# Third layer of a recommendation tower as a weighted sum on VectorE, with fewer waits of VectorE for issued gathers

### Which function is being tuned?

```python
e = jnp.stack([tbl_0[ids[:, 0]], ..., tbl_25[ids[:, 25]]], axis=1)      # [512, 26, 128]
combined = jnp.concatenate([dense_features[:, None, :], e], axis=1)    # [512, 27, 128]
interactions = jnp.einsum('bfd,bgd->bfg', combined, combined)
iu, ju = jnp.triu_indices(27, k=1)
z = jnp.concatenate([dense_features, interactions[:, iu, ju]], axis=1)
h = jnp.concatenate([z, r_dense_features], axis=1)                     # 607 columns
h = jnp.maximum(h @ W_top1 + b_top1, 0.0)                              # 512
h = jnp.maximum(h @ W_top2 + b_top2, 0.0)                              # 256
y = h @ W_top3                                                         # 1
```

### What does the change do?

The second layer is computed with the samples on the partitions: for each of the four chunks of `h1` one matmul of 256 columns, with `h1` as the weights, adds into `ps_mlp`. VectorE adds the bias (`y_bias`), and one further instruction takes the maximum with zero, multiplies by the third layer's weights and sums along the row into `y_sb` (`y_sum`). The third layer's matmuls and ScalarE's half of the second evacuation are gone. Biases and weights of these layers are loaded replicated over the partitions. `y` is stored once for each tile, one number from each partition. The second layer no longer uses `ps_zt`, and TensorE's order of work is changed in the last three tiles. The permutation of the samples moves from the last copy to `zt_evacuate`, `dense_t` is kept in plain order, and `feat` has 27 places for each sample where it had 32. All of VectorE's waits for issued gathers after the tenth are taken out, and GpSimd signals only the first ten.

```diff
-PACED = 27
+PACED = 10
...
-        dense_t = dense_sb.rearrange("d t (s q) -> d t s q", s=S)
+        dense_t = dense_sb
...
-        feat = sb("feat", [P, TILES, Q, S, FP])
+        feat = sb("feat", [P, TILES, Q, S, F])
...
-        w3_sb = sb("w3_sb", [P, M2])
+        w3_rep = sb("w3_rep", [P, P, M2])
         b1_sb = sb("b1_sb", [P, M1])
-        b2_sb = sb("b2_sb", [P, M2])
+        b2_rep = sb("b2_rep", [P, P, M2])
...
-        y_sb = ids_rep[0:1, 0, 0, :]
+        y_sb = sb("y_sb", [P, TILES])
...
-            sp.dma_start(w3_sb[:, :], w3).then_inc(w23_landed, 16)
-            sp.dma_start(b2_sb[:, :], b2).then_inc(w23_landed, 16)
-            sp.wait_ge(y_out, TILES)
-            sp.dma_start(y.rearrange("b o -> o b"), y_sb[:, :]).then_inc(y_stored, 16)
-            sp.wait_ge(y_stored, 16)
+            sp.dma_start(w3_rep[:, :, :].rearrange("b p m -> b (p m)"),
+                         w3.rearrange("p m -> (p m)").partition_broadcast(P)).then_inc(w23_landed, 16)
+            sp.dma_start(b2_rep[:, :, :].rearrange("b p m -> b (p m)"),
+                         b2.rearrange("p m -> (p m)").partition_broadcast(P)).then_inc(w23_landed, 16)
+            for t in range(TILES):
+                sp.wait_ge(y_out, t + 1)
+                sp.dma_start(y[t * P:(t + 1) * P, :], y_sb[:, t:t + 1]).then_inc(y_stored, 16)
+            sp.wait_ge(y_stored, 16 * TILES)
...
-                nc.scalar.activation(dense_t[:, :, :, :].rearrange("d t s q -> d t q s"),
-                                     ps_dense.rearrange("d (t q s) -> d t q s", t=TILES, s=S), ACT.Copy).then_inc(dense_out, 1)
+                nc.scalar.activation(dense_t[:, :, :], ps_dense.rearrange("d (t b) -> d t b", b=P), ACT.Copy).then_inc(dense_out, 1)
...
-            def h2_first_half(t):
-                act.wait_ge(h2a_done, t + 1)
-                if t == 0:
-                    act.wait_ge(w23_landed, 48)
-                nc.scalar.activation(h2[:, 0, :], ps_mlp[:, 0:P], ACT.Relu, bias=b2_sb[:, 0:1]).then_inc(h2a_out, 1)
...
             def zt_evacuate(t):
                 dve.wait_ge(zt_done, t + 1)
                 for a, b in ((0, 1), (1, PAIR_CHUNKS)):
-                    nc.vector.tensor_copy(pairsT[:, a:b, :], ps_zt[0:PC, a * P:b * P]
-                                          .rearrange("p (c b) -> p c b", b=P)).then_inc(zt_out, 1)
+
+                    nc.vector.tensor_copy(pairsT[:, a:b, :].rearrange("p c (q s) -> p c s q", s=S),
+                                          ps_zt[0:PC, a * P:b * P].rearrange("p (c s q) -> p c s q", c=b - a, s=S)
+                                          ).then_inc(zt_out, 1)
...
-            def h2_second_half(t):
-                dve.wait_ge(h2b_done, t + 1)
+            def y_bias(t):
+
+                dve.wait_ge(layer2_done, t + 1)
                 if t == 0:
                     dve.wait_ge(w23_landed, 48)
-                nc.vector.tensor_scalar(h2[:, 1, :], ps_zt[:, 0:P], b2_sb[:, 1:2], 0.0,
-                                        ALU.add, ALU.max).then_inc(h2b_out, 1)
-
-            def y_evacuate(t):
-                dve.wait_ge(y_done, t + 1)
-
-                nc.vector.tensor_copy(y_sb[0:1, t * P:(t + 1) * P].rearrange("o (q s) -> o s q", s=S),
-                                      ps_mlp[0:1, 0:P].rearrange("o (s q) -> o s q", s=S)).then_inc(y_out, 1)
+                else:
+                    dve.wait_ge(y_out, t)
+                nc.vector.tensor_tensor(h2[:, :, :], ps_mlp[:, 0:H2].rearrange("b (m p) -> b m p", m=M2),
+                                        b2_rep[:, :, :].rearrange("b p m -> b m p"), ALU.add).then_inc(h2_out, 1)
+
+            def y_sum(t):
+
+                dve.wait_ge(h2_out, t + 1)
+                nc.vector.scalar_tensor_tensor(h2[:, :, :], h2[:, :, :], 0.0, w3_rep[:, :, :].rearrange("b p m -> b m p"),
+                                               ALU.max, ALU.mult, accum_out=y_sb[:, t:t + 1]).then_inc(y_out, 1)
...
             one_hots(1, 6, 8)
             let_gathers_in(10)
             low_part(3, 0)
-            let_gathers_in(11)
             one_hots(2, 0, 1)
             low_part(4, 0)
-            let_gathers_in(12)
             one_hots(2, 1, 3)
-            let_gathers_in(13)
...
             h1_second_half(0)
-            h2_second_half(0)
-            y_evacuate(0)
+            y_bias(0)
             zt_evacuate(1)
+            y_sum(0)
             h1_second_half(1)
             turn(2)
             pack_diagonals(2)
-            h2_second_half(1)
-            y_evacuate(1)
+            y_bias(1)
             zt_evacuate(2)
+            y_sum(1)
             h1_second_half(2)
-            h2_second_half(2)
             turn(3)
             pack_diagonals(3)
+            y_bias(2)
             zt_evacuate(3)
-            y_evacuate(2)
+            y_sum(2)
             h1_second_half(3)
-            h2_second_half(3)
-            y_evacuate(3)
+            y_bias(3)
+            y_sum(3)
...
-                    pe.wait_ge(h2b_out, t)
+                    pe.wait_ge(h1b_out, t * M1 // 2)
...
-                    pe.wait_ge(y_out, t)
+                    pe.wait_ge(h2_out, t)
...
-            def layer2(t, m0=0, m1=M2):
+            def layer2(t, c0=0, c1=M1):
+
                 if t == 0:
                     pe.wait_ge(w23_landed, 48)
-                if m0 == 0:
+                if c0 == 0:
                     pe.wait_ge(h1a_out, t + 1)
                     if t == TILES - 1:
-                        pe.wait_ge(y_out, t)
-                for m in range(m0, m1):
-                    for c in range(M1):
-                        if m == 0 and c >= M1 // 2:
-
-                            pe.wait_ge(h1b_out, t * M1 // 2 + c - M1 // 2 + 1)
-                        last = nc.tensor.matmul((ps_mlp, ps_zt)[m][:, 0:P], w2_sb[:, c, m * P:(m + 1) * P],
-                                                h1[:, c, :], start=(c == 0), stop=(c == M1 - 1))
-                    last.then_inc((h2a_done, h2b_done)[m], 1)
-
-            def layer3(t):
-                for c in range(M2):
-                    pe.wait_ge((h2a_out, h2b_out)[c], t + 1)
-                    last = nc.tensor.matmul(ps_mlp[0:1, 0:P], w3_sb[:, c:c + 1], h2[:, c, :],
-                                            start=(c == 0), stop=(c == M2 - 1))
-                last.then_inc(y_done, 1)
...
             layer2(0)
             gram_products(2, 0)
             unit_transpose(12)
-            layer3(0)
             zt_transpose(1)
             gram_products(2, 1)
             unit_transpose(13)
             layer1_first_half(1)
-            layer1_second_half(1)
             unit_transpose(14)
             gram_products(2, 2)
-            layer2(1, 0, 1)
+            layer1_second_half(1)
             gram_products(2, 3)
-            layer2(1, 1, 2)
-            layer3(1)
+            layer2(1)
             unit_transpose(15)
+            unit_transpose(16)
             zt_transpose(2)
-            unit_transpose(16)
             layer1_first_half(2)
             unit_transpose(17)
             gram_products(3, 0)
-            layer1_second_half(2)
             unit_transpose(18)
             gram_products(3, 1)
-            layer2(2, 0, 1)
+            layer1_second_half(2)
             unit_transpose(19)
             unit_transpose(20)
             gram_products(3, 2)
-            layer2(2, 1, 2)
+            layer2(2, 0, 2)
             gram_products(3, 3)
+            layer2(2, 2, 4)
             last_layer1_dense(range(M1))
             zt_transpose(3)
-            layer3(2)
             last_layer1_pairs()
             layer2(3)
-            layer3(3)
 
 
 # ---- launch: one core; the host only lays data out ----
```

More of the change, by code:

```diff
@@ L219, in tower @@
         h1a_done, h1b_done, h1a_out, h1b_out = sem("h1a_done"), sem("h1b_done"), sem("h1a_out"), sem("h1b_out")
-        h2a_done, h2b_done, h2a_out, h2b_out = sem("h2a_done"), sem("h2b_done"), sem("h2a_out"), sem("h2b_out")
+        layer2_done, h2_out = sem("layer2_done"), sem("h2_out")
         gathers_issued = sem("gathers_issued")
-        y_done, y_out, y_stored = sem("y_done"), sem("y_out"), sem("y_stored")
+        y_out, y_stored = sem("y_out"), sem("y_stored")
         def slot_of_all_rows(slot, b0, b1):
@@ L509, in _ @@
             unit_evacuate(11)
-            h2_first_half(0)
             unit_evacuate(12)
@@ L514, in _ @@
             unit_evacuate(14)
-            h2_first_half(1)
             pack_tile(2)
@@ L521, in _ @@
             unit_evacuate(18)
-            h2_first_half(2)
             unit_evacuate(19)
@@ L526, in _ @@
             h1_first_half(3)
-            h2_first_half(3)
         @block.vector
@@ L679, in _ @@
             low_part(3, 0)
-            let_gathers_in(11)
             one_hots(2, 0, 1)
             low_part(4, 0)
-            let_gathers_in(12)
             one_hots(2, 1, 3)
-            let_gathers_in(13)
             one_hots(2, 3, 5)
-            let_gathers_in(14)
             one_hots(2, 5, 6)
```

(40 more changed lines are left out.)

### What does the profiler show before the change?

The page is one execution under the profiler, slowest core; times in us unless marked ns, Lnnn a source line. Parts: engine busy times, 40 slices in busy tenths (PEclk is TensorE's granted clock), DMA queues, the critical chain, the costliest instruction groups (busy, mean ns, idle before and its releaser), DMA issues.

```text
span 104.6 us, 3642 instructions
## 1 busy us (share of the span) xinstructions
PE 95.8 (92%) x1571; PEld 81.9 (78%) x1571; DVE 58.0 (55%) x122; ACT 52.3 (50%) x103; POOL 66.4 (63%) x72
## 2 busy tenths in 40 slices
PE   3999577999899999999999998999999799997991
PEld 3866354878678889899889897996999599986980
DVE  4499867999999996799114022522211820216232
ACT  4699959669999719906004241341123343233210
POOL 3677877887778777787777777777777773000000
PEclk9999999999999999999999999999999999999999
DMA  1899999999289999512221212221211121000000
GB/s 25 235 296 301 334 340 328 354 353 343 82 193 310 372 266 246 172 50 50 56 56 50 55 52 67 60 60 52 55 52 56 50 56 50 6 0 6 0 0 1
DMA packets 8576, 14.36 MB, mean 137 GB/s; under 512 B 2114, under 2 KB 5166, under 8 KB 8561
## 3 DMA queue, kind: packets, MB, share of 16 engines
q1 hardware_dynamic: 6571, 10.06, 30.9%
q0 software_dynamic: 1984, 4.07, 14.2%
q10 hardware_dynamic: 6, 0.01, 0.0%
HBM read 14.13 MB, written 0.00 MB: 135 GB/s over the span
## 4 chain that ended last, share of the span: by engine, by line
PE 67%; POOL 10%; ACT 7%; issue 7%; DVE 5%; DMA 2%; POOLq 0%; ACTq 0%; DVEq 0%
PE ps L823 12%; PE ps L847 11%; POOL rows L283 10%; PE ps L772 7%; PE ps L898 7%; PE ps L814 7%; PE ps L792 7%; PE ps L796 6%; PE ps L775 6%; ACT hi L369 4%; PE ps L840 3%; ACT onehot L394 2%; PE ps L835 2%; DMA ids_sb<-in_ids_gather 2%; PE ps L905 2%
## 5 line engine op out<-in xcount | busy, mean ns | idle before, releaser
L283 POOL DMA_INDIRECT rows<-in_gather_tables,index x62 | 65.4, 1054 | 19.9 <-issue 18.0
L772 PE MATMUL ps<-onehot,hi 128*128 128x512 f32 (+4 forms) x60 | 23.1, 392 | 2.6 <-DVE onehot L553 2.3
L775 PE MATMUL ps<-onehot,lo 128*128 128x512 f32 (+4 forms) x60 | 22.5, 379 | 0.3 <-DVE lo L536 0.2
L421 ACT ACTIVATE feat<-ps 128x384 f32<-128x384 f32 (+2 forms) x17 | 8.4, 505 | 23.2 <-PE ps L814 23.1
L553 DVE TENSOR_SCALAR onehot<-ids_rep,row_no 128x1024 fp32r<-128x1024 int32 (+2 forms) x28 | 17.0, 651 | 2.6 <-ACT ids_rep L359 1.3
L792 PE MATMUL ps<-onehot,hi 128*128 128x256 f32 (+1 forms) x64 | 16.6, 297 | 0.2 <-DVE onehot L569 0.2
L772 PEld LDWEIGHTS ps<-onehot,hi 128*128 128x128 f32 (+2 forms) x60 | 11.4, 190 | 6.7 <-DVE onehot L553 4.1
L536 DVE TENSOR_TENSOR lo<-raw,hi 128x1024 fp32r<-128x1024 f32 (+2 forms) x17 | 14.8, 873 | 1.8 <-ACT hi L369 1.0
L796 PE MATMUL ps<-onehot,lo 128*128 128x256 f32 (+1 forms) x64 | 15.7, 282 | 0.0
L775 PEld LDWEIGHTS ps<-onehot,lo 128*128 128x128 f32 (+2 forms) x60 | 11.3, 188 | 3.0 <-DVE lo L536 1.4
L369 ACT ACTIVATE hi<-raw 128x1024 fp32r<-128x1024 f32 (+2 forms) x17 | 12.7, 775 | 1.8 <-DMA raw<-in_tbl 1.8
(11 more groups left out here) (53 smaller groups left out, 88.7 us busy)
## 6 DMA issues: line engine op xcount, KB each, us to landing
raw<-in_tbl SPq DMA_DIRECT2D x8, 448.0 KB
ids_rep<-in_ids_oh SPq DMA_DIRECT2D x4, 512.0 KB, 6.2
rows<-in_gather_tables,index POOLq DMA_INDIRECT x62, 3.6
w_pairs_sb<-in_w_pairs SPq DMA_DIRECT2D x1, 702.0 KB
raw<-in_tbl SPq DMA_DIRECT2D x3, 192.0 KB
raw<-in_tbl SPq DMA_DIRECT2D x4, 128.0 KB, 2.5
raw<-in_tbl SPq DMA_DIRECT2D x2, 256.0 KB, 4.3
w_dense_sb<-in_w_dense SPq DMA_DIRECT2D x1, 512.0 KB
```

The costliest lines, as they stand in the source:

```text
L283: pool.indirect_dma_start(out=rows[:, u % ROW_BUFS, m, :], out_offset=None, in_=gather_tables, in_offset=bass.IndirectOffsetOnAxis(ap=inde ...
L772: nc.tensor.matmul(out, hi[0:k, RING_AT[i] + c], matrix, start=(c == 0), stop=False)
L775: last = nc.tensor.matmul(out, lo[0:k, RING_AT[i] + c], matrix, start=False, stop=(c == CHUNKS[i] - 1))
```

### What were the times without the change?

| what | value |
|---|---|
| time, median of 3 runs | 106.31 us (106.26 to 106.43) |
| profiled execution: its time, its span | 106.4 us, 104.6 us |
| granted TensorE clock, mean | 1.0 of full speed |
| busy: TensorE, VectorE, ScalarE, GpSimd | 95.8, 58.0, 52.3, 66.4 us |
| TensorE busy in 55 to 80 us, 80 to 94 us | 24.58 of 25.00, 13.42 of 14.00 us |
| third layer of the first tile in the chain of waits | 72.13 us, 0.53 us long |
| second tile in the chain: two halves of the second layer | 1.09 us each, from 79.17 and from 80.96 (the end of the Gram products between them) |
| second tile: third layer ended, next work of TensorE started | 83.29 us |
| third tile in the chain: two halves of the second layer | 1.09 us each, from 90.37 and from 92.45 |
| last tile in the chain: second layer on TensorE | 1.84 us from 99.97 |
| last tile: VectorE's evacuation, third layer, copy of y | 0.36, 0.39, 0.37 us |
| VectorE per op: 128x128 from PSUM, 117x256 from PSUM, 128x512 two inputs in SBUF | 0.348, 0.415, 0.678 us |

### What happened to the run time?

Change in run time: +16.8%.

The kernel after takes 124.35 us (123.25 to 124.92) against 106.28 us: a ratio of 1.168 (1.160 to 1.177), 18 us slower, far outside the range that was given. Of the two runs of the kernel before with small stores added, further down, only that of 110.94 us is compared, as the other, 113.52 us, was a slow run.

The account below looks back on a forecast made before the run. From about 55 us to the end TensorE was taken to bound the kernel. Savings of 3.4 us less a wait of about 0.5 us gave net 2.9 us: 103.4 us predicted, range 102.8 to 104.5.

Parts of the forecast that it names:

- The store becomes 128 pieces of 4 bytes, for which I allow 0.2 us: At the kernel's end: storing y as 128 pieces of 4 bytes was allowed 0.2 us, within a tail said to change little.
- The saving of 3.4 us: TensorE's order in the first three tiles: 0.53, 1.6 and 1.3 us taken out, 3.4 us in sum.
- third layers gone: First tile: the third layer held TensorE for 0.53 us, which goes; the second tile's goes within a 1.6 us saving.
- the hole around the second tile's third layer gone: Second tile: 3.42 us of second and third layer, with a 0.58 us wait, replaced by four wider matmuls: 1.6 us saved.
- half a second layer moved into the wait for VectorE: Third tile: of 2.18 us before the last Gram products about 0.9 stay; the other half fills VectorE's packing wait: 1.3 saved.
- A wait of 0.5 us for the last gather: Last gather lands about 89.0 us, its transpose is wanted at 88.4, so TensorE waits about 0.5 us.
- The tail of evacuation, third layer and copy: At the end: 1.2 us of evacuation, third layer and copy become two VectorE passes of 0.5 us each; little change.
- Dropping the pacing is worth nothing: VectorE's waits for gathers: the last visible one, 0.35 us at 17.62 for the tenth, stays, so removing later ones gains nothing.
- The way to a slower time that was named: Without pacing VectorE crowds some fifteen gathers (0.95 to 1.4 us), the last lands near 95.8: about 109.5 us; slower given 0.03.

### Why was the prediction wrong?

**The main cause.** The new kernel leaves the sums in a column over the partitions and writes each tile's 128 results as 128 separate writes of 4 bytes, all into the same 512 bytes of HBM. With one piece of 2 KB written at the end in their place, and everything else of the change kept, the time was 104.14 us where the full change takes 124.35 and the kernel before 106.3: these stores cost 20.2 us. The profiled executions of the two are 20.6 us apart: 14.9 us lie before the last sum is complete (115.77 for 100.91 us) and 5.8 us behind it, but for rounding.

**What in the stores costs.** In the kernel with the 2 KB piece at the end, 104.14 us, three such stores added in the middle gave 120.24 us into y, 112.80 us into a scratch tensor in HBM with the pieces side by side, 104.55 us there with the pieces 64 bytes apart, 104.34 us with 512 bytes, and 104.13 us with SBUF as destination. So in scratch it is small writes crowded into the same few hundred bytes of HBM that cost 8.5 us, not small writes as such. The 7.4 us more in y are not explained, and pieces at a distance were not tried in y. With all four small stores issued behind the last sum the time was 112.45 us: most of the loss needs stores that are issued while other work is in flight. The Trainium skill, "DMA: Bandwidth & Descriptors", section Specifications, states that below 512 bytes a transfer is done by read-modify-write. Writes of 4 bytes waiting for each other's read-modify-write would be one account of it; no run here looks inside the memory, and writes of 4 bytes at a distance cost nothing visible.

**How they reach the rest.** Behind a store the packets of the other DMA queues are long. In the 2 us from 74 us, gather packets took 0.83 us each where they take 0.11 us in the kernel with one piece, and the packet of instructions 3.07 in place of 1.12 us. The same page of the Trainium skill, section Back-pressure in remote DMA, states for transfers between cores that "Stalled writes stall the source SDMA engine's other queues too"; these long packets agree with it on one core, though that the store's writes were held is inferred. TensorE then waits, in the Gram products, for nothing that the profile names. The stretches that begin at 79.1 and at 95.7 us hold the stalls: the Gram products of the first end 7.2 us later than without the small stores, and the second adds 4.3 us. After each stall the granted clock was low, 0.50 over 3.6 us and 0.56 over 3.3 us, and the second layer took 3.78 for 1.99 us; the work that follows the two stalls adds 3.3 us. But for rounding, 7.2, 4.3 and 3.3 make the 14.9 us.

By which way the stores stop TensorE is open. The first stall begins at 79.4 us, 1.1 us after the late packet of instructions has ended (75.2 and 3.07 us), and lasts to 84.3 us. At the second, TensorE stops at 96.3 and starts again at 98.95 us, just behind another late packet of instructions (95.7 and 2.98 us), but stops again for 0.87 us after three matmuls; no gather was in flight. So late instructions can account for part of the second stall at most.

**The sum's parts, one by one.**

- "The store becomes 128 pieces of 4 bytes, for which I allow 0.2 us": this is the step that failed. It was an allowance without a row. From the last sum to the end about 7 us passed, where 1.5 us passed behind the last copy of the old kernel, and the three stores before it, for which the sum has no term, cost the larger part. That nothing waits for a transfer did not make it free: gather packets behind one took 0.83 us for 0.11.
- The saving of 3.4 us, from third layers gone, the hole around the second tile's third layer gone, and half a second layer moved into the wait for VectorE: right in kind and too large. Without the small stores the last second layer started at 98.09 for 99.80 us, a gain of 1.7 us. Three rows were not counted. The evacuation of the transposed pairs, which now does the permutation, went from 0.415 to 0.625 us and from 0.292 to 0.385 us, and in the third tile the first half of the first layer took 2.9 us from the transposes of the pairs on, where it took 2.3 (without the transposes of a unit that stood in between). A half of the second layer took 1.06 us and not 0.9. And the moved half filled the wait for VectorE more than wholly: from the last Gram products to the transposes 2.1 us passed, before 1.8. These three make 1.1 of the 1.7 us that are missing; another 0.2 us was gone ahead of the first tile's second layer (69.10 for 68.86 us), behind the same evacuation.
- A wait of 0.5 us for the last gather, wanted at 88.4 us: without the small stores it did not come. The transposes of the last two units ran at 89.09 us without a wait, later than the sum had them.
- The tail of evacuation, third layer and copy "changes little": without the small stores it fell from 1.24 to 0.94 us, two VectorE passes of 0.42 us where 0.5 was estimated.
- Dropping the pacing is worth nothing: right. With all pacing put back the kernel with one piece took 103.94 us for 104.14, ratios of 0.979 for both, and the last gather started at the same time.
- The way to a slower time that was named, gathers crowded out by VectorE, is not what happened: the last gather started at 86.30 for 86.15 us. The form of the stores was not among the ways to a slower time; it had only the 0.2 us.

With the 2 KB piece in place of the small stores the change was a gain of 2.2 us, 104.14 for 106.3 (ratio 0.979, 0.976 to 0.981). That kernel does not store the sums: to bring them from a column into a row would cost something that no run shows.

### What carries over to other kernels?

Before a reduction is moved so that its result stands in a column over the partitions, price the way out to HBM: look at how many bytes are contiguous on both sides, and avoid writing neighbouring words of one stretch of HBM in many pieces of 4 bytes, above all while other work is in flight; issued at the end, four such stores still took 9.6 us. A store that nobody waits for is not free; ask what else the DMA engines carry at that moment. When TensorE waits for "issue" in its densest stretch, look at the packets' mean time on the other queues just before, and at what was issued ahead of them.

### What did the runs show of the hardware that was not expected?

- A store of 128 pieces of 4 bytes into the same 512 bytes of HBM took about 7 us (issued by about 116.1, end at 123.1 us); four such stores, issued one behind the other, took 9.6 us together. 64 bytes apart the same writes cost less than the runs scatter by (104.08 and 105.02 for 104.14 us).
- The store's own packets show as 8 ns each; the cost shows on other queues (gather packets 0.83 for 0.11 us), in the wait for landing, and in waits of TensorE for which the profile names no cause.
- A stall of TensorE of a few microseconds is paid again: the granted clock afterwards was 0.50 over 3.6 us, and the second layer took 3.78 for 1.99 us.
- How much such stores cost depends on the kernel around them: three of them, into y, cost 4.6 us in the kernel before (110.94 for 106.3 us) and 16.1 us in the new order of work (120.24 for 104.14 us). Why is not settled.
